# Routing the last three sequences of a mixture-of-experts layer as one group, with eight give-backs ahead of its sends

## What was changed

The groups of routing are now sequences 0 to 2, 3 to 4 and 5 to 7, where before 5 and 6 were a group and 7 one by itself. The choice and slots of sequences 5 and 6 move from ahead of the first expert tile into the pieces that VectorE does between the first expert tiles, so that those pieces work on 6 token tiles in place of 2. GpSimd's order changes too: it gives back expert tiles 0 to 7 first, then issues all 24 sends of the last group, and then gives back the rest.

```diff
--- before.py
+++ after.py
@@ -45,7 +45,7 @@
     ROW = sent.shape[1]
     REGION = TOK + P
 
-    ROUTE = [(0, 3), (3, 5), (5, 7), (7, 8)]
+    ROUTE = [(0, 3), (3, 5), (5, 8)]
     GT = max(TB * (hi - lo) for lo, hi in ROUTE)
 
 
@@ -534,10 +534,6 @@
             residual_and_bias(NB - 1)
             send(1, 3)
             rstd(NB - 1, mv_c, rstd_c, s_mvc, s_rsc)
-            for k in range(4):
-                send(2, k)
-            for k in range(2):
-                send(3, k)
             last_slot = pool.to_reg(TOK * TOP_K - 1)
 
             def give_back(n):
@@ -549,7 +545,11 @@
                     out_offset=bass.IndirectOffsetOnAxis(ap=home[:, n % YR:n % YR + 1], axis=0),
                     bounds_check=last_slot, oob_is_err=False).then_inc(s_back[n % BACK], 16)
 
-            for n in range(TILES):
+            for n in range(BACK):
+                give_back(n)
+            for k in range(6):
+                send(2, k)
+            for n in range(BACK, TILES):
                 give_back(n)
 
 
@@ -852,12 +852,11 @@
 
             start_experts()
             steps(0, 1)
-            places(2)
             normed_by_width(NB - 1)
             steps(1, 3)
             logits(NB - 1)
             steps(3, 8)
-            places(3)
+            places(2)
             steps(8, TILES + 2)
 
             wait_out(pe, TILES - 1)
@@ -1065,7 +1064,7 @@
             normed_by_width(NB - 1)
             steps(1, 3)
             x_copy(4)
-            scores(3)
+            scores(2)
             gate(3)
             out_copy(1)
             steps(4, 5)
@@ -1461,24 +1460,22 @@
                 run(dequant_pair, i - 1, 2)
                 run(conv_sides, i - 1, 1)
                 run(hidden_scales, i - 2, 1)
-            choose(2)
             adapter1_stats(NB - 1)
             adapter1_norm(NB - 1)
-            destinations(2)
             steps(0, 2)
             keep_logits(NB - 1)
             steps(2, 3)
-            group_sums(3)
+            group_sums(2)
             steps(3, 4)
-            group_ranks(3)
+            group_ranks(2)
             steps(4, 5)
-            top_experts(3)
+            top_experts(2)
             steps(5, 6)
-            choices(3)
+            choices(2)
             steps(6, 7)
-            weights(3)
+            weights(2)
             steps(7, 8)
-            destinations(3)
+            destinations(2)
             steps(8, 10)
             list_sizes(True)
             steps(10, 11)
```

## What the kernel has to compute

```python
x = x + L0_ffn(L0_cond(x, ...), ...)
xf = L1_cond(x, ...).reshape(-1, H)             # 2048 x 256
scores = sigmoid(xf @ router_weight.T)          # 16 experts in 4 groups
s_choice = scores + router_bias
# the 2 best groups by the sum of their 2 best experts, then the 4 best experts
w = scores[chosen]; w = w / (w.sum() + 1e-20) * 2.5
for e in range(16):
    y_e = silu(xf @ w_gate[e].T) * (xf @ w_up[e].T) @ w_down[e].T
    out = out + combine[:, e:e + 1] * y_e
return x + out
```

## The kernel as it stood

| what | value |
|---|---|
| time, median of 3 | 368.54 us (367.54 to 368.82) |
| the profiled execution's own time | 367.6 us |
| its span in the trace | 365.8 us |
| mean granted TensorE clock | 0.963 |
| PE busy | 327.4 us (90%) |
| VectorE busy | 276.2 us (76%) |
| ScalarE busy | 202.5 us (55%) |
| GpSimd busy | 181.5 us (50%) |
| sends (L514) | 64, 65.2 us busy, 1,018 ns each |

### One profiled run, no edit

The page is one execution under the profiler, slowest core; times in us unless marked ns, Lnnn a source line. Parts: engine busy times, 40 slices in busy tenths (PEclk is TensorE's granted clock), DMA queues, the critical chain, the costliest instruction groups (busy, mean ns, idle before and its releaser), DMA issues.

```text
span 365.8 us, 7458 instructions
## 1 busy us (share of the span) xinstructions
PE 327.4 (90%) x1912; PEld 249.2 (68%) x1912; DVE 276.2 (76%) x913; ACT 202.5 (55%) x403; POOL 181.5 (50%) x224
## 2 busy tenths in 40 slices
PE   8977788989997959879858998999999999999995
PEld 3543666868785748667646466788888888888742
DVE  1489899999999999989875857874456555565696
ACT  1448777678788835997264258555444344443301
POOL 4510111212121027675788537777777777777630
PEclk9988999999999886998989999999999999999999
DMA  6634358737473006264262186896955553779796
GB/s 219 186 108 93 104 124 254 241 76 228 138 256 72 2 2 95 100 125 116 74 146 88 62 231 195 215 240 195 301 191 166 152 160 115 221 221 373 259 357 230
DMA packets 56120, 61.54 MB, mean 168 GB/s; under 512 B 10754, under 2 KB 51213, under 8 KB 56080
## 3 DMA queue, kind: packets, MB, share of 16 engines
q1 hardware_dynamic: 47440, 41.83, 42.6%
q0 software_dynamic: 6864, 16.86, 13.0%
q10 hardware_dynamic: 1776, 2.38, 1.9%
HBM read 39.85 MB, written 23.15 MB: 172 GB/s over the span
## 4 chain that ended last, share of the span: by engine, by line
PE 41%; DVE 39%; POOL 7%; issue 6%; ACT 3%; DMA 1%; SPq 0%; DVEq 0%; POOLq 0%; ACTq 0%
PE p_tok L804 18%; PE p_tok L826 10%; POOL sent L514 5%; DVE cb L1174 5%; PE p_pair L795 5%; DVE q L1188 4%; DVE gb L1163 4%; DVE cb L1179 3%; PE p_tok L560 3%; DVE ya L1126 2%; DVE ya L1122 2%; DVE q L1148 2%; DVE bn_a L1114 1%; DVE bn_c L1114 1%; DVE yk L1122 1%
## 5 line engine op out<-in xcount | busy, mean ns | idle before, releaser
L804 PE MATMUL p_tok<-gate_up,x1T 128*128 x316 | 81.5, 380 | 0.0
L514 POOL DMA_INDIRECT sent<-rows,dest x64 | 65.2, 1018 | 26.9 <-issue 18.0
L1396 DVE SCALAR_TENSOR_TENSOR ya<-zk,act,p_tok 128x128 f32<-128x128 f32 x79 | 27.4, 347 | 49.3 <-ACT zk L1005 48.2
L804 PEld LDWEIGHTS p_tok<-gate_up,x1T 128*128 128x128 f32 x316 | 53.9, 190 | 4.5 <-issue 0.4
L883 ACT ACTIVATE x1T<-p_pair 128x256 f32<-128x256 f32 x79 | 30.2, 383 | 34.0 <-PE p_pair L795 33.4
L826 PE MATMUL p_tok<-down,za 128*128 x158 | 47.9, 386 | 0.0
L1005 ACT ACTIVATE zk<-p_tok 128x128 f32<-128x128 f32 x79 | 22.0, 278 | 35.0 <-PE p_tok L804 35.0
L547 POOL DMA_INDIRECT done<-zb,home x31 | 31.1, 1004 | 10.9 <-issue 5.5
L795 PE MATMUL p_pair<-ident,act 128*128 128x128 f32 x158 | 30.3, 274 | 0.8 <-DMA act<-sent 0.7
L826 PEld LDWEIGHTS p_tok<-down,za 128*128 128x128 f32 x158 | 23.8, 191 | 6.5 <-issue 0.4
L795 PEld LDWEIGHTS p_pair<-ident,act 128*128 128x128 f32 x158 | 22.0, 142 | 8.8 <-issue 1.1
(11 more groups left out here) (249 smaller groups left out, 751.2 us busy)
## 6 DMA issues: line engine op xcount, KB each, us to landing
act<-sent SPq DMA_DIRECT2D x79, 129.0 KB, 3.1
gate_up<-in_gate_upT SPq DMA_DIRECT2D x4, 1024.0 KB, 6.8
rows<-done SPq DMA_DIRECT2D x8, 512.0 KB, 7.4
sent<-pad SPq DMA_DIRECT2D x17, 129.0 KB
ga<-in_l_gamma SPq DMA_DIRECT2D x16, 128.0 KB, 3.9
be<-in_l_beta SPq DMA_DIRECT2D x16, 128.0 KB, 5.1
down<-in_downT SPq DMA_DIRECT2D x4, 512.0 KB, 7.7
xTb<-in_xT SPq DMA_DIRECT2D x7, 256.0 KB, 3.1
```

The lines of the kernel that those rows point to most:

```text
L514: pool.indirect_dma_start(out=sent[:, :], in_=rows[:, t % RT, c, :], in_offset=None, out_offset=bass.IndirectOffsetOnAxis(ap=dest[:, t, c: ...
L804: ins = pe.matmul(p_tok[:, n % 2 * 512:n % 2 * 512 + 2 * HI], xTe[n % 2][:, k, :], gate_up[:, bass.ds(e, 1), k, :], start=k == 0, stop=k = ...
L1396: dve.scalar_tensor_tensor(he[n % 2], sg[n % 2], xr[n % XR][:, D + 1:D + 2], p_tok[:, n % 2 * 512 + HI:n % 2 * 512 + 2 * HI], ALU.mult, AL ...
```

## Forecast, written ahead of the run

Expert tiles on TensorE bound the kernel from about 212 us, at about 1.63 us a tile, unless tile 24's hand-over starves them. 368.5 + 18.2 stall + 1 clock = 387.7 us; predicted 387.5, between 382 and 392.5 us.

## Measured

The edit cost 5.2% of the run time.

The changed kernel takes 389.62 us (median of 4, 387.3 to 390.61) against 368.64 us before (median of 4). That is 21.0 us slower. The ratio on record is 1.0519, with a 95% interval of 1.0459 to 1.0578, which also holds the quotient of the two medians, 1.0569. The profiled execution has a span of 388.8 us, 23.0 us above the span before; its own time was 390.57 us, at the upper end of the four.

The account below looks back on a forecast made before the run.

Parts of the forecast that it names:

- The gate: Hand-over to tile 24, which needs all 24 late sends in HBM, starves TensorE: a stall of about 18 us.
- The start of the sends: On GpSimd, give-back 7 starts near 234.7 us and the first late send near 236.0 us.
- The length of the row of sends: On GpSimd, 30.8 us for 23 steps from first to last late send; the last starts at 266.8 us.
- From the last send to TensorE: 6.45 us from the last send's start to TensorE's turn; tile 24 at 273.2 us in place of 255.04.
- The spare time: Before the change tile 24 could be turned at 252.6 us, TensorE asking at 255.04: 2.4 us to spare.
- The clock: Granted clock at the lower level, 0.50, after TensorE's long stall before tile 24: 1 us added.
- The tail: GpSimd's give-backs behind the late sends catch up at 1.29 us against 1.63 and cost nothing.
- 24 sends started within 12.6 us: Sends on GpSimd 0.55 us apart, 236 to 248.6 us, leave the time at 368.5 us; within 0.3% had chance 0.02.

## Review

### Why the prediction was right

The changed kernel was forecast 19.0 us slower, at 387.5 us within 382 to 392.5 (its terms add up to 387.7), and measured 21.0 us slower, at 389.62 us. The main cause of the measured outcome is the one forecast: the tile behind the first 24 (tile 24) may be loaded only when all 24 late sends, those of sequences 5 to 7, have landed; the change starts these sends on GpSimd 22.2 us later than before, counted from the last early send (the last one of sequences 0 to 4); and TensorE has nothing to do for 15.8 us. Several sizes in the sum were off, in both directions.

These windows of the changed kernel show the stall and the clock behind it (stretch, length, busy time of PE, weight load, VectorE, ScalarE and GpSimd, granted clock, DMA share, GB/s):

```profile
255.00:260.00 5.00, 5.00 (x29) 4.12 (x27) 1.82 (x9) 2.93 (x10) 3.84 (x4) 1.00 0.30 106
...
265.00:270.00 5.00, 0.00 (x0) 0.00 (x0) 0.00 (x0) 0.00 (x0) 3.81 (x4) 0.50 0.30 106
270.00:276.00 6.00, 0.00 (x0) 0.00 (x0) 0.00 (x0) 0.00 (x0) 4.48 (x6) 0.50 0.40 129
276.00:278.00 2.00, 1.92 (x6) 1.64 (x7) 0.00 (x0) 0.38 (x1) 1.40 (x2) 0.50 0.92 253
278.00:279.40 1.40, 1.40 (x6) 0.91 (x5) 0.58 (x3) 0.28 (x1) 1.08 (x2) 0.50 0.95 329
279.40:281.00 1.60, 1.60 (x10) 1.37 (x9) 0.04 (x2) 0.94 (x3) 1.30 (x2) 0.99 1.05 304
```

From 265 to 276 us TensorE, VectorE and ScalarE do nothing, GpSimd issues its last sends (up to 270.33 us) and the first give-backs behind them, and the DMA engines are busy for 0.3 to 0.4 of the time. So neither bandwidth nor VectorE holds the kernel there; it is the single row of indirect DMAs on GpSimd.

Four lines of the trace of before bear on two of the points below: TensorE's first turn of an expert tile, SyncE's waits for the late sends (L412), and its load of tile 24.

```profile
211.26 0.94 PE L795 MATMUL p_pair<-ident,act 128*128 128x128 f32 x4 [0.67 <-DMA act<-sent]
...
L412 SPq EVENT_SEMAPHORE  x5: 17/28/28, 244.1 to 251.0; - x5
...
SPq L412 <- DMA sent<-rows,dest: 2.3, 1, 2.3
...
251.80 0.33 SPq L394 DMA_DIRECT2D act<-sent  x1
```

Point by point:

- **The gate.** The forecast said that tile 24 becomes the hand-over that ends last. That is what happened. With only GpSimd's order changed (eight give-backs ahead of the sends, routing as before) the kernel took 387.02 us, and with only the regrouping (the sends ahead of all give-backs) 386.30 us, beside 369.19 us for the kernel before on the same chip. Either part alone makes most of the loss, since either puts the 24 sends behind about the same moment: the slots of the last sequence, or the output of expert tile 7. From the last early send to tile 24 the two parts alone add 15.5 and 15.2 us, both together 17.95. The further 2.5 us are the wider routing pieces on VectorE between the first expert tiles, which delay the output of tile 7 that the first send then waits for.
- **The start of the sends.** The forecast put the first at 236.0 us. Without the 3.1 us by which this execution was late already at the last early send, it was at 237.6 (240.72 - 3.09). The forecast let the wider routing pieces add 3 us on VectorE, of which 1 would be absorbed in its gaps and 1 won back where the slots of sequences 5 and 6 no longer delay the first expert tile: a net 1 us. This term was set too small. The net was 2.5 us, by the end of ScalarE's copy of tile 7 (239.17 - 3.09 = 236.1 us, before 233.6).
- **The length of the row of sends.** 30.8 us were taken from the kernel before for the 23 steps from the first start to the last, a mean of 1.34 us, and 29.6 measured. The usual step is 1.27 us in both traces; one send was stretched here (1.48 us in place of 0.96), and two before (1.74 and 1.76).
- **From the last send to TensorE.** From the start of the last send to TensorE's turn, 6.45 us were taken from the gate ahead of the first tile; it was 5.75. The turn that was read for it, at 211.76 us, was the second tile's: the first began at 211.26, 5.95 us after the last early send. The start of the sends (1.6 us later than forecast), their shorter row (1.2) and this way (0.7) nearly cancel: tile 24 was forecast 18.2 us late and was 17.95 late, counted from the last early send.
- **The spare time.** The forecast gave the kernel before 2.4 us of spare time at tile 24. Its trace leaves less: SyncE issued the load of tile 24 at 251.80 us, and with the 2.1 us that the same load took in the stalled kernel it is there at 253.9 at the earliest, with TensorE asking at 255.04. That is 1.1 us at most, and it may be nothing, as the loads just behind took 3.6 to 3.8 us. With eight give-backs between the two groups of sends the last send started 10.4 us later (counted from the last early send), and tile 24 was only 7.2 us late, because the way from the last send to TensorE is shorter in a stalled kernel: 5.6 us there and 5.75 with the whole change, against the 8.87 us between the same two moments before (255.04 - 246.17), of which up to 1.1 are spare. Most of it is the landing: SyncE's last wait for a send ended at 251.0 us before, 4.8 us after that send's start, and the last send of the changed kernel landed in 2.6 us.
- **The clock.** 1 us was added for it by guess, and that term was too small. The granted clock fell to 0.50, the 1.2 GHz level, in the stall and came back 3.3 us after TensorE had work again. From tile 24 to the end the kernel took 112.72 us against 110.76 before; with matmuls whose results nobody reads filling the stall it took 111.1, so the clock's part is 1.6 us. "TensorE: Matmul & The Clock Gate" of the Trainium skill, in the section on the HAM clock gate, says that the throttled state is the default and that activity releases it; the windows above agree, 0.50 in the idle stretch and 1.00 after.
- **The tail.** The forecast let the give-backs behind the sends catch up for nothing, at 1.29 us against 1.63 for a tile. The trace agrees: the last ones wait for VectorE's copies again, as before, and with the clock held up the stretch behind the stall is 0.3 us longer than the one before (111.1 against 110.76).
- **What is left.** 17.95 and 1.96 us make 19.9 of the 21.0 us between the medians, and of the 23.0 between the two profiles. The other 3.1 us of the profiles lie ahead of the last early send; 2.7 of them are there at 60 us, before anything is routed and where both kernels issue the same instructions. In the other profiles the last early send came 2.8 us later than before with GpSimd's order alone changed, 0.3 with the regrouping alone, 0.1 with the give-backs between the sends and 0.6 with the stall filled, so this part does not follow the change. The kernel before itself took 368.22 to 372.62 us in six executions and 373.96 in a seventh. What makes an execution late there was not tried, and the 1.1 us between 19.9 and 21.0 stay open.

The forecast had named 24 sends started within 12.6 us as the strongest way not to be slower. They took 29.6 us.

"DMA: Bandwidth & Descriptors" of the Trainium skill, in the section on SWDGE, HWDGE and iDMA, says that DMAs issued from GpSimd, direct and indirect, have their descriptors computed there in software. The trace agrees in so far as a send occupies GpSimd: 23 of the 24 hold it for 0.96 us each, and the next starts 1.27 us after the start of the one before, with the DMA engines nearly always busy (245 to 250 us) as with 0.3 of their time busy (255 to 270 us).

### What to carry to other kernels

Where work is let in early and the rest is gated by a count of all transfers, the gate is the start of the last transfer: write down when the first can start, multiply the pitch by the number behind it, add the way from the last start to the consumer, and compare with the moment at which the consumer asks. Batching the preparation into one larger group took away the overlap, because two thirds of the transfers (16 of 24) had been going out while the last third was still being prepared, and it moved VectorE's work onto the path as well (2.5 us). Work of an in-order engine that is ready but not urgent should not stand ahead of what the gate counts: eight give-backs between the sends put the last send 10.4 us later and cost 7.2 us at the gate.

### What the runs showed of the hardware

- A send by indirect DMA kept its pitch of 1.27 us on GpSimd with the expert tiles running and with TensorE, VectorE and ScalarE idle. Its time to landing was another matter. The trace gives it for some of the sends only: 3.8 to 7.0 us for four of the kernel before (started 230.7 to 234.5 us, when the padding of the table was being written), and 2.4 to 3.0 us (median 2.6) for the last 16 of the changed kernel, from 251.4 us on, when loads of expert tiles and padding were no longer issued. One trace has both: with the regrouping alone the first four of the 24 sends, beside the padding, landed in 4.2 to 6.3 us, and the last eight in 2.4 to 3.0. That this other traffic makes the difference is likely, and was not tried by itself.
- A shorter stall did not cost less behind its end. After 6.91 us of waiting the stretch from tile 24 to the end was 2.6 us longer than before, and after 15.83 us 2.0, in one profiled execution each. In the kernel with the shorter stall the clock came back between 4.7 and 4.9 us after the restart, and in the one with the longer stall 3.3 us after it. Windows of the kernel with the shorter stall:

```profile
262.30:265.00 2.70, 2.67 (x8) 2.21 (x9) 0.00 (x0) 0.62 (x2) 2.09 (x3) 0.50 0.88 273
265.00:267.20 2.20, 2.20 (x7) 1.73 (x7) 0.61 (x3) 0.81 (x3) 1.59 (x3) 0.51 0.99 300
267.20:270.00 2.80, 2.80 (x17) 2.35 (x16) 1.03 (x6) 1.48 (x5) 2.19 (x3) 1.00 0.89 291
```
